# Gate and up products of the second layer's feed-forward part as three float16 products each, in a four-layer attention and mixture-of-experts kernel

## What was changed

The weights of gate and up (`wg`, `wu`) are split into float16 halves by POOL while the attention of layer 1 runs: four 128x128 blocks in each pair of heads, behind units 0, 1, 3 and 7. The halves go to the place of `w2` (the second weights of layer 0's feed-forward part, no longer needed), so loads of later weights to that place now wait until the chunks are through, and one tile of zeros and ones that lay there moves to `wg`. The tokens are split too: ACT writes a float16 copy `xh` ahead of the float32 one `xnT`, and DVE the low half `xl`. Each gate and up product is now three float16 products into the same PSUM bank. The first two products of chunk 0 stand ahead of the logits, and the rest of chunks 0 and 1 takes the place of five keep-warm matmuls behind the logits. Layers 2 and 3 keep their float32 products.

```diff
--- before.py
+++ after.py
@@ -135,6 +135,7 @@
 
         w1_free = w1[:].rearrange("p e h -> p (e h)")
         w2_free = w2[:].rearrange("p e k c -> p (e k c)")
+        wg_free, wu_free = (w[:].rearrange("p e h -> p (e h)") for w in (wg, wu))
         up2, win3, vin3 = (w1_free[:, k * 1024:(k + 1) * 1024] for k in range(3))
         dn2 = w1_free[:, 3 * 1024:].rearrange("p (k c) -> p k c", c=C)
         wout3 = w2_free[:, 0:1024].rearrange("p (k c) -> p k c", c=C)
@@ -190,7 +191,7 @@
         QA = [narrow_free[:, 2048 + k * P:2048 + (k + 1) * P] for k in range(4)]
         pads = narrow_free[:, 2560:3072]
         pad = [pads[:, k * P:(k + 1) * P] for k in range(4)]
-        VN_parts = [(0, 0, w2_free[:, 3072:4096]), (0, 2, vn0[:]),
+        VN_parts = [(0, 0, wg_free[:, 0:1024]), (0, 2, vn0[:]),
                     (1, 0, narrow_free[:, 4096:6144].bitcast(F32)), (1, 2, narrow_free[:, 6144:8192].bitcast(F32))]
         VN_parts = [(b, kt, v.rearrange("p (k h s) -> p k h s", k=2, s=SLOT)) for b, kt, v in VN_parts]
 
@@ -235,10 +236,32 @@
             s_lgt s_lgs s_ex s_pr s_prT s_slot s_slT s_oh s_og s_ga s_xgh s_xgl s_xg s_ogt s_ogc s_up s_h s_dn s_ys s_cb
             n_p n_hi n_lo n_k n_kf n_zero n_v n_ve n_S n_max n_pad n_mT n_qa n_ST n_exp n_PV n_ou n_tt n_on n_tb n_ot n_y
             s_dve s_pool
-            m_lgt m_sg m_cmb m_cw m_cwT m_up m_act m_v m_ve m_hid m_bc m_h m_y m_yw m_dn""".split()
+            f_hi f_split f_xh f_xl m_lgt m_sg m_cmb m_cw m_cwT m_up m_act m_v m_ve m_hid m_bc m_h m_y m_yw m_dn""".split()
         s = {n: sem(n) for n in names}
 
         block = ctx.enter_context(nc.Block())
+
+        wg16, wu16, w2_16 = (w.bitcast(F16) for w in (wg_free, wu_free, w2_free))
+
+        def hidden_weights(f, second, routed, k):
+
+            if f not in HIDDEN_FROM:
+                return None
+            if f == 1:
+                at, w, n = second * 4096 + k * P, w2_16, 2048
+            elif f == 2:
+                at, w, n = (k * P, wu16, 1024) if routed else (2048 + k * P, wu16, 2 * P)
+            elif routed:
+                at, w, n = second * 2048 + k * P, wg16, 1024
+            else:
+                at, w, n = 2560 + second * 2 * P, wu16, P
+            return w[:, at:at + P], w[:, at + n:at + n + P]
+
+        HIDDEN_FROM = {1: 0}
+
+        def hidden_tokens(f):
+
+            return (xh[:], xl[:]) if f == 1 else (TQ[:, 0:NTOK], TQ[:, NTOK:2 * NTOK])
 
         def unit(u):
             return u // (2 * QT), (u // QT) % 2, u % QT
@@ -311,8 +334,8 @@
                     load(w2[:], "w2", d_f[0])
                 if a == 2:
                     sp.wait_ge(s["s_cb"], 1)
-                load(wo[a][:, :], f"wo{a}", d_wo[a])
                 if a == 1:
+                    load(wo[a][:, :], f"wo{a}", d_wo[a])
                     for dst, name in ((wg[:], "wg"), (wu[:], "wu"), (wd[:], "wd")):
                         load(dst, name, d_f[1])
                 if a == 2:
@@ -323,9 +346,14 @@
                         load(dst, name, d_narrow)
                     load(spread, "spread", d_spread)
                 if a == 3:
-                    for dst, name in ((win3, "win3"), (vin3, "vin3"), (wout3, "wout3"), (wsin3[:], "wsin3"),
+                    for dst, name in ((win3, "win3"), (vin3, "vin3"), (wsin3[:], "wsin3"),
                                       (vsin3[:], "vsin3"), (wsout3[:], "wsout3")):
                         load(dst, name, d_f[3])
+
+                    sp.wait_ge(s["m_v"], V_BASE[1] + len(CHUNKS[1]))
+                    load(wo[NARROW], "wo2", d_wo[NARROW])
+                    load(wo[3], "wo3", d_wo[3])
+                    load(wout3, "wout3", d_f[3])
 
                 if a > 1:
                     load_weights(a)
@@ -350,6 +378,19 @@
                 pool.tensor_copy(hi, src).then_inc(s["s_pool"], 1)
                 pool.wait_ge(s["s_pool"], chain[0] + 3 * i + (k + 1))
                 pool.tensor_tensor(lo, src, hi, ALU.subtract).then_inc(s["s_split"], 1)
+
+            def split_hidden(n, src, hi, lo):
+
+                pool.tensor_copy(hi, src).then_inc(s["f_hi"], 1)
+                pool.wait_ge(s["f_hi"], n)
+                pool.tensor_tensor(lo, src, hi, ALU.subtract).then_inc(s["f_split"], 1)
+
+            def split_gates(i, k):
+
+                w, second = ((wg_free, 0), (wu_free, 1))[k // 2]
+                at = i * (2 * P) + k % 2 * P
+                hi, lo = (w2_16[:, bass.ds(at + (second * 4096 + n), P)] for n in (0, 2048))
+                split_hidden(i * 4 + (k + 1), w[:, bass.ds(at, P)], hi, lo)
 
             def split_narrow_weights():
 
@@ -435,6 +476,8 @@
                         if u == 1:
                             pool.wait_ge(s["s_v"], (WIDE[a] * PAIRS + i) * B)
                         split_pair(a + 1, i - 1, (1, 3, 7).index(u))
+                    if a == 1 and u in (0, 1, 3, 7):
+                        split_gates(i, (0, 1, 3, 7).index(u))
 
             chain = [0]
             pool.wait_ge(s["s_const"], 3 + NGROUP)
@@ -460,6 +503,9 @@
                     for j in range(QUADS):
                         maxima_rows(j)
                 else:
+                    if a == 1:
+                        pool.wait_ge(s["s_cb"], 1)
+                        pool.wait_ge(d_f[1], 48)
                     with pool.Fori(0, PAIRS - 1) as i:
                         pair(a, i, False, True)
                     pair(a, PAIRS - 1, False, False)
@@ -469,6 +515,7 @@
                 if a + 1 == NARROW:
 
                     pool.wait_ge(s["s_xn"], NT * (2 * a + 2))
+                    pool.wait_ge(s["f_split"], HIDDEN_SPLIT[1])
                     for b, kt, v in VN_parts:
                         pool.memset(v[:, :, :, NHD + 1:SLOT], 0.0).then_inc(s["n_zero"], 1)
                         pool.memset(v[:, :, :, NHD:NHD + 1], 1.0).then_inc(s["n_zero"], 1)
@@ -885,16 +932,43 @@
                 attend(a, PAIRS - 1, 1, 1)
                 out_project(a, PAIRS - 1, 1)
 
+            def product_hi(f, c, second):
+
+                h, l = hidden_weights(f, second, *CHUNKS[f][c])
+                out, tokens = bank[4 + 2 * second + c % 2][:], hidden_tokens(f)[0]
+                pe.matmul(out, h, tokens, start=True, stop=False)
+                pe.matmul(out, l, tokens, start=False, stop=False)
+
+            def product_lo(f, c, second):
+
+                h, l = hidden_weights(f, second, *CHUNKS[f][c])
+                return pe.matmul(bank[4 + 2 * second + c % 2][:], h, hidden_tokens(f)[1], start=False, stop=True)
+
+            def begin_hidden(f):
+
+                pe.wait_ge(s["f_split"], HIDDEN_SPLIT[f])
+                pe.wait_ge(s["f_xh"], HIDDEN_FROM[f] + 1)
+                for second in range(2 if f in V_BASE else 1):
+                    product_hi(f, 0, second)
+
             def route_by_expert(f):
                 transpose_tokens(s["s_xn"], NT * (2 * f + 1), 5, (41, 15)[f])
-                keep_warm(5, 2)
+                if f in HIDDEN_FROM:
+                    keep_warm(5, 1)
+                    begin_hidden(f)
+                else:
+                    keep_warm(5, 2)
                 pe.wait_ge(s["s_xc"], TOKENS32[2 * f + 1])
                 for t in range(NT):
                     mm = pe.matmul(bank[1][:, t * EC_E:(t + 1) * EC_E], xnT[:, t * P:(t + 1) * P], gw[f][:], start=True,
                                    stop=True)
                 mm.then_inc(s["s_lgt"], 1)
 
-                keep_warm(5, 5)
+                if f in HIDDEN_FROM:
+                    for c in range(2):
+                        hidden_chunk(f, c)
+                else:
+                    keep_warm(5, 5)
                 pe.wait_ge(s["s_pr"], f + 1)
                 for j in range(QT):
                     mm = pe.transpose(bank[2][0:B * EC_E, j * P:(j + 1) * P],
@@ -968,32 +1042,49 @@
 
             def route_by_token(f):
                 transpose_tokens(s["s_xn"], NT * (2 * f + 1), 6, 15)
-                keep_warm(6, 2)
+                if f in HIDDEN_FROM:
+                    keep_warm(6, 1)
+                    begin_hidden(f)
+                else:
+                    keep_warm(6, 2)
                 pe.wait_ge(s["s_xc"], TOKENS32[2 * f + 1])
                 for t in range(NT):
                     mm = pe.matmul(bank[1][:, t * TC_E:(t + 1) * TC_E], xnT[:, t * P:(t + 1) * P], gw[f][:], start=True,
                                    stop=True)
                 mm.then_inc(s["m_lgt"], 1)
 
-            def hidden_chunks(f):
-
-                pe.wait_ge(d_f[f], {1: 48, 2: 80, 3: 96}[f])
-                for c, (routed, k) in enumerate(CHUNKS[f]):
-                    cols = slice(k * P, (k + 1) * P)
-                    e, half = k // 2, slice((k % 2) * P, (k % 2 + 1) * P)
-                    if f == 1:
-                        w = wg[:, e, half]
-                    elif f == 2:
-                        w = (up2 if routed else sup2)[:, cols]
+            def hidden_chunk(f, c):
+
+                if f not in HIDDEN_FROM:
```

(48 more changed lines are left out.)

## The program it belongs to

```python
def _L1_ffn_ref(x, gate_w, Wg, Wu, Wd):
    E, I = (8, 256)
    ...
    logits = jnp.einsum('bsd,de->bse', x, gate_w)
    affinity = jax.nn.softmax(logits, axis=-1)
    affinity_T = jnp.transpose(affinity, (0, 2, 1))
    gating, index = jax.lax.top_k(affinity_T, K)
    x_sel = x[b_idx, index]
    g = jnp.einsum('bekd,edi->beki', x_sel, Wg)
    u = jnp.einsum('bekd,edi->beki', x_sel, Wu)
    h = jax.nn.silu(g) * u
    out = jnp.einsum('beki,eid->bekd', h, Wd)
    contrib = out * gating[..., None]
    x_out = jnp.zeros_like(x).at[b_idx, index].add(contrib)
    return x_out
...
x = x + jnp.tanh(g_xattn[1]) * _L1_xattn_ref(_layernorm(x, axis=-1), ctx_1024, ...)
x = x + jnp.tanh(g_ffn[1]) * _L1_ffn_ref(_layernorm(x, axis=-1), ...)
```

## The kernel as it stood

| what | before |
|---|---|
| time, median of 3 (lowest to highest) | 682.37 us (680.36 to 685.41) |
| the profiled execution: its time / its span | 686.63 us / 684.8 us |
| busy over the span: PE, DVE, ACT, POOL | 634.6, 481.6, 412.9, 268.4 us |
| 40 to 140 us (attention of layer 0): PE, DVE, ACT, POOL | 99.35, 87.61, 81.22, 62.70 us |
| 205 to 335 us (attention of layer 1): PE, DVE, ACT, POOL | 123.15, 107.07, 96.69, 60.44 us |
| 347 to 375 us (chunks of layer 1): PE, DVE, ACT, POOL | 27.61, 17.08, 19.29, 18.76 us |
| 375 to 390 us (expert outputs of layer 1): PE, DVE, ACT, POOL | 15.00, 9.34, 0.62, 3.82 us |
| granted TensorE clock in these four stretches (1.00 is 2.4 GHz) | 1.00 in each |

### Profiler output for the unedited kernel

One profiled execution on the slowest core, in us unless ns is written; L12 is line 12 of the kernel. 1 busy time (PEld: TensorE's weight loads), 2 busy tenths in 40 slices (PEclk: granted clock), 3 DMA queues, 4 the chain that ended last, 5 costly groups with the idle time before them and its releaser, 6 DMA issues.

```text
span 684.8 us, 14757 instructions
## 1 busy us (share of the span) xinstructions
PE 634.6 (93%) x4640; PEld 394.0 (58%) x4640; DVE 481.6 (70%) x1182; ACT 412.9 (60%) x872; POOL 268.4 (39%) x441
## 2 busy tenths in 40 slices
PE   7899999989897999999899978889897999999897
PEld 3566666654583666666544823445463666666545
DVE  5699988837637888888373777942476888888423
ACT  4688788820236877787256137852526877787361
POOL 2466666640002554555267111210412554545151
PEclk9799999999999999999999988967999999999999
DMA  5670000000016000000000200000000000000000
GB/s 157 241 314 0 0 0 0 0 2 0 1 56 224 1 0 0 0 0 1 0 1 0 93 1 1 2 1 1 1 1 1 1 1 0 0 0 0 1 1 16
DMA packets 8061, 19.20 MB, mean 28 GB/s; under 512 B 2516, under 2 KB 4824, under 8 KB 7384
## 3 DMA queue, kind: packets, MB, share of 16 engines
q1 hardware_dynamic: 8024, 18.71, 7.4%
HBM read 18.44 MB, written 0.26 MB: 27 GB/s over the span
## 4 chain that ended last, share of the span: by engine, by line
PE 74%; DVE 12%; issue 5%; ACT 3%; POOL 3%; DMA 1%; SPq 1%; POOLq 0%; DVEq 0%
PE bank L565 13%; PE bank L585 13%; PE bank L507 11%; PE bank L556 6%; PE bank L557 6%; PE bank L992 4%; PE bank L997 3%; PE bank L593 3%; PE bank L1037 3%; PE bank L1007 2%; DVE nmax L1457 2%; POOL prob L383 2%; PE bank L710 2%; PE bank L671 1%; PE bank L947 1%
## 5 line engine op out<-in xcount | busy, mean ns | idle before, releaser
L383 POOL TENSOR_SCALAR prob<-prob,prec 128x512 f32<-128x512 f32 x192 | 132.6, 693 | 172.9 <-DVE prec L1392 167.7
L1124 ACT ACTIVATE prob<-bank,nmax 128x512 f32<-128x512 f32 x192 | 132.0, 687 | 31.7 <-DVE nmax L1387 18.2
L565 PE MATMUL bank<-ident,prob 128*128 128x128 f32 x768 | 121.2, 281 | 9.7 <-POOL prob L383 9.7
L565 PEld LDWEIGHTS bank<-ident,prob 128*128 128x128 f32 x768 | 86.2, 141 | 49.4 <-issue 20.4
L1387 DVE TENSOR_REDUCE nmax<-bank 128x1 f32<-128x512 f32 x128 | 87.2, 682 | 16.2 <-PE bank L557 14.3
L585 PE MATMUL bank<-PT,V 128*64 128x256 f32 x768 | 94.1, 386 | 2.7 <-ACT V L1105 2.7
L1397 DVE COPY PT<-bank 128x512 f32<-128x512 f32 x96 | 66.0, 687 | 31.6 <-PE bank L565 30.1
L556 PE MATMUL bank<-LK,TQ 128*128 (+1 forms) x192 | 73.4, 382 | 4.8 <-ACT prob L1124 2.5
L585 PEld LDWEIGHTS bank<-PT,V 128*64 128x64 f32 x768 | 50.9, 136 | 42.0 <-issue 21.4
L557 PE MATMUL bank<-LK,LQ 128*128 (+1 forms) x192 | 73.2, 381 | 0.0
L494 PE MATMUL bank<-ones 128*128 128x512 f16 x248 | 64.7, 405 | 1.8 <-POOL g L345 1.5
(11 more groups left out here) (295 smaller groups left out, 1152.0 us busy)
## 6 DMA issues: line engine op xcount, KB each, us to landing
w<-in_w SPq DMA_DIRECT2D x2, 2048.0 KB, 13.1
wst<-in_wv SPq DMA_DIRECT2D x3, 512.0 KB, 5.5
wst<-in_wq SPq DMA_DIRECT2D x3, 512.0 KB, 4.0
wo<-in_wo SPq DMA_DIRECT2D x2, 512.0 KB, 9.8
wst<-in_wk SPq DMA_DIRECT2D x2, 512.0 KB, 4.8
wg<-in_wg SPq DMA_DIRECT2D x1, 1024.0 KB, 18.0
wu<-in_wu SPq DMA_DIRECT2D x1, 1024.0 KB, 19.9
wd<-in_wd SPq DMA_DIRECT2D x1, 1024.0 KB, 22.5
```

The lines of the kernel that those rows point to most:

```text
L383: pool.tensor_scalar(prob[:, u % 4, :], prob[:, u % 4, :], prec[:, u:u + 1], 1.0, ALU.mult, ALU.mult).then_inc(s["s_pn"], 1)
L565: mm = pe.transpose(bank[T_BANK[u % 2]][:, kt * P:(kt + 1) * P], prob[:, u % 4, kt * P:(kt + 1) * P], ident[:])
L1124: act.activation(prob[:, u % 4, :], bank[S_BANK[u % 2]][:], ACT.Exp, bias=nmax[:, u:u + 1], scale=SCALES[a] if BIASED[a] else 1.0, accum_o ...
```

## Timing with the edit

Faster: a run takes 1.2% less time than it did.

The kernel after takes 674.63 us (median of 4, 672.39 to 676.99), the kernel before in the same series 683.85 us: a ratio of 0.9877, with an interval from 0.9833 to 0.9921 (here and below the ratio is estimated over the executions of a series and is not the quotient of the two medians). The profiled execution took 672.52 us with a span of 670.7 us.

The account below looks back on a forecast made before the run. PE's 32 back-to-back gate and up products, 27.5 us, were taken to bound the kernel between 347.8 and 375.2 us. Terms -7.5 + 0.3 + 0.4 = -6.8 us gave 675.6 us, range 671.5 to 680.5.

Parts of the forecast that it names:

- Price of a product: Layer 1 gate and up products: each falls from 0.86 to about 0.66 us, a chunk from 1.72 to about 1.32.
- Early chunks: Four of 32 products move behind the logits into keep-warm time; extra copy and two products delay logits by about 0.9 us.
- Splits: 32 splits cost POOL about 0.75 us each, 24 us in a half-idle stage; counted as 0.4 us.
- The rival, half of POOL's work on the chain: Splits push `normalise` behind PE's transposes in every pair; kernel would end near 687 us; slower given 0.08.
- what ends the stage: Layer 1 feed-forward: DVE's search ends before the products; the stage takes about 20 us, giving 7.5 us back.
- the next bound: After PE's 18.5 us of products: POOL's multiplication, 1.27 us a chunk, some 1.33 with its wait.
- 1.5 us for the start: Added at the stage's start, where chunk 2 waits until ACT has loaded its table and emptied a bank.
- POOL's backlog: At the expert outputs, which stay in float32 on PE and are slow enough for POOL's backlog.
- what the delay costs: Logits and probabilities come about 0.9 us later; part lies inside the 1.5 us start, so 0.3 more is counted.

## Afterwards

### Why the prediction was right, and the steps that missed

The forecast was 675.6 us, 6.8 us less than before; two series measured a gain of 1.2% each (ratios of 0.9877 and 0.9879), 683.85 to 674.63 us and 683.27 to 676.46 us. That the first median lies within 1 us of the forecast is in part luck, as the interval of the gain runs from 5 to 11 us.

**Main cause.** Gate and up products were the chain of the feed-forward part of layer 1: 32 float32 products of 0.86 us, 27.5 us without a gap. As three float16 products each, with four of the 32 moved ahead of and behind the logits, partly into time that keep-warm matmuls filled, the rest took 18.1 us, and the part, from the layer norm that opens it to the next, fell from 52.40 to 45.15 us. With float16 alone in the old place it took 47.18 us, with the early place alone in float32 50.72 us: 5.2 and 1.7 us of the 7.25.

**Price of a product.** The prediction read it from twelve float16 matmuls of 128 columns in 0.67 us; three of 512 columns have the same number of columns. It gave 1.32 us a chunk, and 1.30 was measured. By "TensorE Precision Notes" on the page "FP8 and Floating Point Precision" of the Trainium skill, true FP32 takes four passes through the array; the trace agrees, with 0.86 us for a float32 product and 0.215 for one float16 matmul, so three against four passes.

**Early chunks.** That four products leave the stage, and that ACT's extra copy and two products ahead of the logits delay them by 0.9 us, held. Counted from the start of the tokens' transposes, DVE's first step on the logits came at 2.89 us before and 3.74 us after. The prediction did not see that the place also shortens a gap. With the same float16 products in the old place, PE waited 0.74 us for tokens that now come behind one more copy, against 0.56 us ahead of the early products; then the granted clock was 0.61 on average for 4.4 us, and the part took 1.1 us more than the moved work explains. That the gap made the clock fall is inferred from this one profile; the three profiles with the early products, with their 0.56 us, have 1.00 there.

**Splits.** The prediction counted 0.4 us for 24 us of additional POOL work, because the attention of layer 0 bore three of the four splits per pair with PE busy 99 of 100 us. Measured: the attention of layer 1 went from 137.80 to 138.14 us with the change and to 138.15 us with the splits and the later loads alone, while POOL was busy for 21 us more. The rival, half of POOL's work on the chain, would have added 12 us.

**The step that missed: what ends the stage.** The prediction said that DVE's search ends before the products and took POOL's multiplication as the next bound. The first was true only before the change. Counted from the rsqrt of the layer norm that opens the part, the search ended at 24.3 us then and ends at 26.4 us now, as it starts 0.9 us later and its last instructions took 1.3 us longer; it is the chain now, and the products end 0.4 us ahead of it. The prediction had 20 us from the transposes of the probabilities to the expert outputs, and it was 19.6: 18.1 us of products, 0.66 us of wait ahead of them, 0.4 us of search behind them and 0.3 us for the slots' transposes, where the prediction had 1.5 us for the start alone. With four of 16 search rounds left out, the part got 0.38 us shorter, and not 3.8. POOL's backlog cost nothing, since the expert outputs need only two chunks per 1.8 us.

**A second one: what the delay costs.** The prediction charged only 0.3 us of the 0.9 us by which logits and probabilities come later, as the rest would lie inside the 1.5 us for the start of the stage. No part of it did. Counted from the rsqrt, the transposes of the probabilities ended at 6.30 us before and 7.17 us after, so 0.87 us were paid in full; behind them the way to the expert outputs went from 27.7 to 19.6 us, 8.1 won and not 7.5. The two misses of 0.6 us cancel. So the sum of the terms, 6.8 us, met the 6.9 of layer 1's parts partly by luck.

**What stays open.** The parts of layer 1 account for 6.9 us; the medians moved by 9.2 and 6.8 us, and the intervals run from 5 to 11 us. In the profiles most of the spread lies in the attention of layer 2, 73.9 to 83.4 us at granted clocks of 0.98 to 0.82. The four profiles with float16 products have 73.9 to 81.3 us there and the three without 78.8 to 83.4: no part of it is shown to belong to the change, and a small share isn't ruled out.

### What to carry to other kernels

A float32 matmul chain in which weights are known early can be bought down by a quarter with split float16 products, if another engine has idle time for the splits in an earlier stage; read that price from a stage that already carries such work. Before counting a gain in full, add up every chain that runs beside the one made shorter, with the delays that the change itself gives them: here a search that had 9.5 us of room ended up last. Where a copy is put ahead of what PE waits for, look whether a gap opens there and what the granted clock does behind it; here one profile hints at a cost, and no more. Compare stages between fixed instructions, not spans, when the clock varies from run to run.

### What the runs showed of the hardware

In layer 1, DVE's scan of 16x256 elements, near the end of the search, took 0.68 us before and 1.65 us after, and the comparison ahead of it 0.53 and 0.83 us, with the same operands. DVE's and POOL's timelines of the kernel before in layer 0, where POOL stands idle, then in layer 1, and of the kernel after in layer 1:

```profile
174.18 0.68 DVE L1602 TENSOR_TENSOR_SCAN cs<-ones,mk 16x256 f32<-16x256 f32 x1
174.89 0.41 DVE L1603 TENSOR_TENSOR cs<-cs,mk 16x256 f32<-16x256 f32 x1
```

```profile
363.16 0.53 DVE L1600 TENSOR_SCALAR mk<-wk 16x256 f32<-16x256 f32 x1
363.73 0.68 DVE L1602 TENSOR_TENSOR_SCAN cs<-ones,mk 16x256 f32<-16x256 f32 x1
...
364.00 1.48 POOL L408 TENSOR_TENSOR prob<-prob,hS 128x512 f32<-128x512 f32 x1 [0.46 <-ACT hS L1276]
...
364.44 1.32 DVE L1603 TENSOR_TENSOR cs<-cs,mk 16x256 f32<-16x256 f32 x1
```

```profile
362.67 0.83 DVE L1702 TENSOR_SCALAR mk<-wk 16x256 f32<-16x256 f32 x1
...
363.32 2.93 POOL L449 TENSOR_TENSOR V<-V,hS 128x512 f32<-128x512 f32 x2
...
363.53 1.65 DVE L1704 TENSOR_TENSOR_SCAN cs<-ones,mk 16x256 f32<-16x256 f32 x1
365.21 1.31 DVE L1705 TENSOR_TENSOR cs<-cs,mk 16x256 f32<-16x256 f32 x1
```

In the kernel before, POOL stood idle from 363.55 to 364.00 us, so the scan started ahead of POOL's multiplication; the scan took its 0.68 us and the multiplication 1.48 us instead of 1.27. The instruction behind the scan, which also reads two SBUF inputs, started while that multiplication ran and took 1.32 us, against 0.41 in layer 0. After the change POOL multiplied without a pause, the scan started behind a multiplication, and it was the scan that took long. With the float16 products in the old place, again under a busy POOL, it took 1.66 us. In all seven profiles the scan took 0.68 us in layer 0; in layer 1 it took 0.68 us with float32 products and 1.64 to 1.66 us with float16 ones.

By section 1, "Specifications", of the page "GPSIMD Engine Reference" of the Trainium skill, POOL shares its SBUF interfaces with VectorE, with contention against DVE instructions that read two SBUF inputs, as this scan does. The rows agree with it, and in them it was each time the instruction that started second that took longer than with the other engine idle, but no run took POOL's work away from under the scan alone. The slower scan and comparison cost about 1.3 us of the search after the change; the 0.9 us of the instruction behind the scan were there before it too.
